# The mixed rows loaded by four transfers, two of them issued by ScalarE, whose layers are written out

**Profiler page.** The page is one execution under the profiler, slowest core; times in us unless marked ns, Lnnn a source line. Parts: engine busy times, 40 slices in busy tenths (PEclk is TensorE's granted clock), DMA queues, the critical chain, the costliest instruction groups (busy, mean ns, idle before and its releaser), DMA issues. The chain is left out here.

```text
span 1919.0 us, 99350 instructions
## 1 busy us (share of the span) xinstructions
PE 1686.9 (88%) x44176; PEld 991.9 (52%) x44176; DVE 1113.2 (58%) x1907; ACT 699.2 (36%) x903; POOL 91.1 (5%) x76
## 2 busy tenths in 40 slices
PE   8889999988999999889999989999999477777777
PEld 6766666665555555645555564343333243535353
DVE  5367777754777777367777753333333346464645
ACT  2223333322333333223333324555555234343434
POOL 0000000000000000000000000000000104040404
PEclk9899999988999999899999989999999768585959
DMA  7045555423777777167777723333333200000000
GB/s 234 22 134 169 170 167 165 160 100 128 259 261 263 258 259 249 51 234 258 266 257 260 253 103 110 121 121 121 121 121 121 63 1 12 0 11 0 5 0 5
DMA packets 123764, 269.26 MB, mean 140 GB/s; under 512 B 21149, under 2 KB 71902, under 8 KB 123550
## 3 DMA queue, kind: packets, MB, share of 16 engines
q1 hardware_dynamic: 93358, 159.84, 24.5%
q10 hardware_dynamic: 30320, 108.17, 16.4%
HBM read 138.99 MB, written 102.76 MB: 126 GB/s over the span
## 5 line engine op out<-in xcount | busy, mean ns | idle before, releaser
L516 ACT ACTIVATE b_buf<-ps 128x1024 f32<-128x1024 f32 x256 | 261.9, 1023 | 588.1 <-PE ps L398 588.1
L636 DVE STREAM_TRANSPOSE y_sb<-ps 128x512 f32<-128x512 f32 x384 | 252.3, 696 | 258.5 <-PE ps L412 258.5
L619 DVE STREAM_TRANSPOSE u_sb<-ps 128x1024 f32<-128x1024 f32 x256 | 312.7, 1222 | 152.8 <-PE ps L361 152.8
L398 PEld LDWEIGHTS ps<-consts,u_sb 64*64 64x64 f32 x16384 | 272.6, 136 | 126.1 <-issue 126.1
L398 PE MATMUL ps<-consts,u_sb 64*64 64x64 f32 x16384 | 298.5, 222 | 12.8 <-issue 7.0
L627 DVE STREAM_TRANSPOSE x_turned_g<-b_buf 128x512 f32<-128x512 f32 x384 | 242.6, 671 | 0.0
L361 PE MATMUL ps<-tt,consts 64*64 64x256 f32 (+1 forms) x2048 | 220.1, 448 | 23.1 <-DMA tt<-mixed 11.7
L387 PE MATMUL ps<-x_in,conv_sb 64*64 64x512 f32 x1536 | 210.3, 615 | 20.5 <-DMA x_in<-x_pixels 15.5
L412 PE MATMUL ps<-x_turned_g,consts 32*64 32x256 f32 x6144 | 222.6, 393 | 6.4 <-ACT spec L521 3.8
L412 PEld LDWEIGHTS ps<-x_turned_g,consts 32*64 32x64 f32 x6144 | 116.3, 133 | 130.7 <-issue 111.7
L422 PEld LDWEIGHTS ps<-consts,y_sb 128*32 128x32 f32 x7680 | 90.7, 113 | 127.2 <-DVE y_sb L636 110.3
(11 more groups left out here) (142 smaller groups left out, 1340.8 us busy)
## 6 DMA issues: line engine op xcount, KB each, us to landing
x_pixels<-b_buf ACTq DMA_DIRECT2D x192, 512.0 KB, 5.8
x_in<-x_pixels SPq DMA_DIRECT2D x192, 512.0 KB, 8.2
mixw<-in_mix_w SPq DMA_DIRECT2D x150, 128.0 KB, 8.3
tt<-mixed SPq DMA_DIRECT2D x256, 60.0 KB
tt<-mixed SPq DMA_DIRECT2D x256, 40.0 KB
mixw<-in_mix_w ACTq DMA_DIRECT2D x10, 640.0 KB, 4.0
x_in<-in_x_cols SPq DMA_DIRECT2D x64, 64.0 KB, 3.6
x_a<-in_x_rows SPq DMA_DIRECT2D x16, 192.0 KB, 3.8
```

The costliest lines, as they stand in the source:

```text
L398: last = mm(x_ps[x * 64:(x + 1) * 64, y, t * 64:(t + 1) * 64], u_sb[y * 64:(y + 1) * 64, t * 128 + x * 64:t * 128 + (x + 1) * 64], inv_h[y ...
L516: act.activation(b_buf[u][:, :], x_f, ACT.Gelu).then_inc(act_b, 1)
L619: dve.transpose(u_sb[:, :].rearrange("p (x o b) -> p o x b", o=C, b=2), u_ps.rearrange("p k (n o q) -> p o (k n) q", o=C, q=4)).then_inc(d ...
L636: last = dve.transpose(y_sb[:, :].rearrange("p (k c q) -> p c k q", c=C, q=4)[:, n * 16:(n + 1) * 16], ps[:, 2 + 4 * n:4 + 4 * n, 0:256].r ...
```

**Timings so far.**

| | before |
|---|---|
| median of 3 runs | 1926.69 us (1921.88 to 1929.46) |
| the profiled execution, its own time | 1920.78 us |
| its span in the trace | 1919.0 us |
| TensorE matmuls busy | 1686.9 us, 88% |
| VectorE busy | 1113.2 us, 58% |
| ScalarE busy | 699.2 us, 36% |
| DMA queue q1 (issued by SyncE) | 159.84 MB, 24.5% of 16 engines' span |
| DMA queue q10 (issued by ScalarE) | 108.17 MB, 16.4% of 16 engines' span |

**Reference program.**

```python
x = coords @ fc0_w + fc0_b
for sw, cw, cb in (...):                     # 4 layers
    x_ft = rfft2(x, norm='ortho')
    out  = einsum('bixy,ioxy->boxy', x_ft[:, :, :20, :20], sw)   # 20x20 modes
    x1   = irfft2(out padded with zeros, norm='ortho')
    x2   = einsum('bchw,oc->bohw', x, cw) + cb[None, :, None, None]
    x    = gelu(x1 + x2)
x = gelu(x @ fc1_w + fc1_b)
return (x @ fc2_w + fc2_b)[..., 0]
```

**Patch.** Both transfers of `tt` per image become two, one for each source partition, so four in all. Within the image loop the odd chunks are no longer issued by SyncE but by ScalarE, behind its pixel store (in the last layer behind its second Gelu). TensorE's wait counts four transfers instead of two. ScalarE's loops over the images are written out, in place of a hardware loop. What is loaded, the buffers and the images' order stay.

```diff
 def load_tt(i, part, rows, n):
-    sp.dma_start(tt[i % 2][rows:rows + 2 * MODES, 0:n],
-                 mixed[i:i + GI + 1:GI, :, part, :].rearrange("r k a c -> r k (a c)")).then_inc(ld_tt[i % 2], 16)
+    for r in range(2):
+        sp.dma_start(tt[i % 2][rows + r * MODES:rows + (r + 1) * MODES, 0:n],
+                     mixed[r * GI + i:r * GI + i + 1, :, part, :].rearrange("r k a c -> r k (a c)")).then_inc(ld_tt[i % 2], 16)
...
 if i + 3 < GI:
     after(sp, pe_u, v + 2)
     load_tt(i + 3, EVEN, 0, 384)
-    load_tt(i + 3, ODD, 64, 256)
...
 def inverse_w(v, parity, u, loads):
-    pe.wait_ge(ld_tt[u], loads * 32)
+    pe.wait_ge(ld_tt[u], loads * 64)
...
+def load_odd(i, v):
+    after(act, pe_u, v + 2)
+    for r in range(2):
+        act.dma_start(tt[i % 2][64 + r * MODES:64 + (r + 1) * MODES, 0:256],
+                      mixed[r * GI + i:r * GI + i + 1, :, ODD, :].rearrange("r k a c -> r k (a c)")).then_inc(ld_tt[i % 2], 16)
...
     act.dma_start(x_dram[ds(i, 1)].rearrange("i p f -> p (i f)"), b_buf[u][:, :]).then_inc(st_x[u], 16)
+    if i + 3 < GI:
+        load_odd(i + 3, v)
...
     if not at(i, 0):
         head(i - 1, 1, 1 - u)
+    if i + 3 < GI:
+        load_odd(i + 3, v0 + i)

 if layer < LAST:
-    image_loop(act, layer_pass, UNROLL[layer])
+    for i in range(GI):
+        layer_pass(i, i // 2, i % 2)
...
 else:
-    image_loop(act, last_pass, UNROLL[layer])
+    for i in range(GI):
+        last_pass(i, i // 2, i % 2)
```

**After the run.** New time over old: 1.0065, so slower.

| | before | after |
|---|---|---|
| median of 5 runs | 1926.69 us (1921.55 to 1930.54) | 1938.88 us (1929.54 to 1941.62) |
| ratio | | 1.0065, 95% interval 1.0039 to 1.009 |
| the profiled execution, its own time | 1920.78 us | 1929.54 us |
| its span | 1919.0 us | 1927.7 us |
| layer 0, first to last `inverse_w` | 313.7 us | 311.8 us |

The change makes the kernel slower, by 12 us in the medians. The four lines on the layers are read off the timelines: from the start of the first image's inverse transform over w to that of the last one's, 63 images. They hold the answer: layers 0 to 2 together became 25.6 us shorter (1.9 + 11.0 + 12.7), layer 3 became 35.7 us longer. The sum is 10.1 us, and the profiled spans differ by 8.7 us; the rest lies between and around the layers.

What follows compares the result with a forecast made beforehand. TensorE was taken to set the pace of the image loops, held back a little in layer 1 by the pixel request loop. 1926.7 - 12 (x_in waits) + 1 (layers' starts) gave about 1916 us, range 1900 to 1932.

Steps and rivals of the forecast that it cites:

- ScalarE gets two more issues, inside the 2.74 us that it idles before each Gelu: no cost.: ScalarE's queue: two added issues, about 1.07 us by SyncE's present pair, fit its 2.74 us idle before each Gelu; no cost.
- In layer 3 TensorE is busy 80 of 80 us, so nothing is to be won there.: Layer 3's image loop: TensorE is busy 80.00 of 80.00 us and sets the pace, so no gain was counted.
- x_in lands sooner and most of the 15.5 us of waits go: 12 us.: Layer 1's convolution: pixels land some tenths of a microsecond sooner, removing 12 of TensorE's 15.5 us in 79 waits.
- the DMA engines' total work: Pixel landing: if total DMA work, not queue order, sets it, time stays near 1926 us; within 0.5% had chance 0.34.
- The waits for tt lie mostly at the layers' starts; 1 us of loss there.: Layers' starts: SyncE issues even rows only after the mix, now as two transfers per image; 1 us of loss.
- Takes 40 KB out of SyncE's queue, and the pieces may spread more evenly.: SyncE's queue, which carries x_in: 40 KB less per image and smaller tt transfers make pixels land sooner; gain 12 us.
- The strongest way to the other side: the odd rows come late behind the pixel store.: Layers 1 and 2: odd rows 0.2 us late in 126 images lose 25 us; about 1948 us; slower had chance 0.18.
- The written-out loops cost nothing: ScalarE's image loops, written out instead of a hardware loop: no cost was counted.

**Why the prediction was wrong.**

The forecast was 1916 us, faster, and 1938.88 us was measured, slower. The main cause is the last layer: it became 35.7 us longer, since ScalarE issues the two odd transfers there between two Gelus on the path that sets the pace. The first three layers together became 25.6 us shorter, which hides most of the loss. With only the last layer's odd transfers back on SyncE the kernel took 1903.12 us, 20 us less than the kernel before on the same chip, and the last layer 332.0 us instead of 367.4.

- **"ScalarE gets two more issues, inside the 2.74 us that it idles before each Gelu: no cost."** This is the step that failed, twice over. The idle time was read in layer 1 and used for all layers. In the last layer ScalarE has three Gelus per image, and the Gelu of the next image started 1.02 us after the one before it, with no idle time between. The trace before could tell: from 1220 to 1300 us ScalarE was busy 47.55 of 80 us, but with TensorE at 80 of 80 any delay of an activation that TensorE waits for goes straight into the time. The other error was the size: 1.07 us for the pair of issues was SyncE's row for two whole transfers. The pair of pieces takes 1.50 us in the last layer, and 2.92 us in layer 1 (at 704 us), behind the store; in layers 1 and 2 TensorE waited 20.8 us for ScalarE's Gelu, where it had waited for the pixels before. The period of the last layer's images rose from 5.31 to 5.90 us in 60 of its 63 intervals; 60 x 0.59 is 35.4 us of the 35.7.
- **"In layer 3 TensorE is busy 80 of 80 us, so nothing is to be won there."** True, but I went on as if nothing could be lost there. A stage whose bounding engine has no idle time is where an added wait costs its full length.
- **"x_in lands sooner and most of the 15.5 us of waits go: 12 us."** The direction held and the size was half: layers 1 and 2 became 11.0 and 12.7 us shorter. The pixels did land sooner: in 5.6 us instead of 8.6 in the kernel that keeps the change but has the last layer's odd rows on SyncE (500 to 560 us). So the DMA engines' total work, the forecast's reason for a time near 1926 us, didn't set the landing: the bytes are the same. What makes up the other half isn't shown wait by wait.
- **"The waits for tt lie mostly at the layers' starts; 1 us of loss there."** At the four starts TensorE waited 6.2 us before and 9.6 us after, 3.4 us more. But the starts held only about half of the 11.7 us of waits put down to tt, and in all TensorE stood idle 23.1 us before the inverse transform over w. In the changed kernel this was 9.8 us: within the layers hardly any of it was left.
- **"Takes 40 KB out of SyncE's queue, and the pieces may spread more evenly."** Of these two reasons the second was the one that opened the gain. With the odd rows moved to ScalarE but transferred whole, layers 1 and 2 took 316 us each, 6 us more than before. With the pieces alone, all issued by SyncE, the median image took 4.4 to 4.5 us instead of 4.9, but SyncE could no longer keep up, and the layers took 308.8 and 310.9 us. Only both together gave 299 and 297 us. Neither reason gave the gain by itself, which the forecast didn't say.
- **"The strongest way to the other side: the odd rows come late behind the pixel store."** With whole transfers this happened: TensorE waited 26.7 us for them in 280 us of layer 1. With the pieces it didn't, and it wasn't what made the kernel slower. The time given for this case, 1948 us, was also added up wrongly: with 25 us lost, no gain and the 1 us at the layers' starts it is 1926.7 + 25 + 1, about 1953 us.
- **The written-out loops cost nothing**, as forecast: alone they gave 1921.99 us in one run, beside 1922.97 us for the kernel before on the same chip.

How the pieces spread can be read from the page's line on DMA packets. First the kernel before, then the kernel after:

```profile
DMA packets 123764, 269.26 MB, mean 140 GB/s; under 512 B 21149, under 2 KB 71902, under 8 KB 123550
```
```profile
DMA packets 132992, 269.40 MB, mean 140 GB/s; under 512 B 30365, under 2 KB 81118, under 8 KB 132766
```

The bytes are nearly the same, but there are 9216 more packets under 512 B. These are the 4-byte records by which a transfer reports its end: there are 12254 of them in the trace before and 21470 in the one after. 512 transfers became 1024; 1024 x 10 - 512 x 2 = 9216 exactly, which fits 10 engines for each piece and 2 for a whole transfer. The packet records of ScalarE's queue from 1220 to 1300 us say the same: 600 packets of 1024 bytes and 30 of 4 bytes with whole transfers of 40 rows, so 2 reports each, and 555 and 271 with pieces of 20 rows, about 10 each. The Trainium skill has this rule in "DMA: Bandwidth & Descriptors", section "Why a DMA increments its semaphore by 16 and not by 1": a transfer runs on the largest number of engines, at most 16, that divides its outermost sizes. A whole transfer's source begins with a dimension of 2 partitions, a piece's with the 20 modes. By that rule 2 and 10 engines come out; the count of packets agrees.

Two engines with all of an image's mixed rows can explain a limit that the mean share of 0.73 hides. The records of packets from 500 to 700 us of the kernel before have these medians:

```
bytes   what            median ns   per image on one of the two engines (estimate)
4096    x_in            159         8   1.27 us
4096    pixel store     162         8   1.30 us
1024    mixing weights   46         8   0.37 us
1536    even rows        65        20   1.30 us
1024    odd rows         46        20   0.92 us
```

The sum is 5.2 us against a period of 4.92, and with 2 packets per piece and engine instead of 20 (four pieces, 0.44 us in place of 2.22, if a packet takes as long as before) it is 3.4 us. In the changed kernel the median packets of tt took as long there, but the mean of the even rows' rose from 65 to 155 ns, so this is a low estimate. The split over engines is worked out, not recorded per engine, and packets of the two queues may overlap, so that these two engines were full is an estimate. What the runs show is that the pieces were needed to shorten layers 1 and 2, and that the move without the pieces lengthened them.

**What to carry to other kernels.**

Read the room for new work in every stage that gets it, not in the one whose rows are at hand: the same two issues that went with a net gain in layers 0 to 2 cost 36 us in a last layer where TensorE had no idle time. A DMA issue on a computing engine is an instruction of that engine; price it by its own duration in its own queue, and let SyncE issue where SyncE has time (3.08 of 5.31 us in the last layer). And when a small transfer has an outermost dimension of 2, count the 4-byte completion records before believing a mean DMA share.

**What the runs showed of the hardware that I had not expected.**

- An issue on ScalarE that ends inside a running activation can still postpone the next one. In the last layer of the kernel before, two Gelus in a row started 1.01 to 1.02 us apart, the second before the first (1.11 us) had ended. With one 0.51 us issue beside the first, 47 of 60 pairs were 1.23 to 1.37 us apart and 12 stayed at 1.01 to 1.02; on average 0.24 us per image was lost. Why some pairs were spared isn't shown.
- Moving an issue to another engine relieves only the queue that it leaves. "DMA: Bandwidth & Descriptors", section "Rules for kernel authors" of the Trainium skill, says that spreading transfers over issuing engines only saves the sequencer's issue time. The runs agree: the odd rows moved whole gave nothing in layers 1 and 2, and moved as pieces they gave just what SyncE's full queue had lost.
- The same issue can cost twice as much in another stage: a pair of 20 KB pieces took ScalarE 1.50 us in the last layer and 2.92 us in layer 1, behind the 512 KB store. The second piece is the dear one: in layer 1 the medians are 0.75 us for the first and 2.15 us for the second, in the last layer 0.73 us for each. The store ahead can't be the whole cause, as a whole transfer of 40 KB behind it took 0.53 us. The cause stays open.
- The packets of the pieces can be slower. In the last layer the median 1536-byte packet took 65 ns in the kernel before and 281 ns in the changed one, and the DMA share rose from 0.36 before to 0.48 at fewer GB/s (121 to 111). That ten engines then read one source partition at once is a likely cause, but not shown: in layer 1 of the changed kernel the median stayed at 65 ns. It cost no time: with the pieces and the odd rows on SyncE the last layer took 332.0 us, at a share of 0.52. A DMA share that rises needs a look at the bytes before it is read as load.
